# Wider down-products, more low parts on GpSimd, and a new order of the last units in a one-core ViT layer

## The edit

Units are counted 0 to 17 over both chunks. Wide down-products were in units 9 to 13 (tiles 2 and 3); now units 5, 6, 7 of the first chunk and unit 14 have them as well, with a second fold at the end of the first chunk, and units from 5 on have a bank per tile. GpSimd made the low parts of steps 18 to 27; now it makes those of steps 10 to 15 and 18 to 33. The spreads of steps 30 and 31 stand behind the down-products of their turn, and the weighing of step 31 one turn later. The down-products of unit 17 go step by step over the tiles, where they went tile by tile.

```diff
-NARROW = 2 * UNITS - 4
+WIDE = tuple(range(UNITS - 4, UNITS - 1)) + tuple(range(UNITS, 2 * UNITS - 3))
+FOLDS = (UNITS - 1, 2 * UNITS - 3)
+POOLED = tuple(range(HC - 8, HC - 2)) + tuple(range(HC, 2 * HC - 2))
...
-            if u >= UNITS:
-                return bank[2 * (u % 2) + t - CHUNKS[-1][0]], 0
-            return bank[u % 2], (t - CHUNKS[u // UNITS][0]) * D
+            k = t - CHUNKS[u // UNITS][0]
+            if u >= WIDE[0]:
+                return bank[2 * (u % 2) + k], 0
+            return bank[u % 2], k * D
+
+        def by_pool(i):
+
+            return i in POOLED
...
-            return UNITS <= u < NARROW and not stacks(t)
+            return u in WIDE and not stacks(t)
...
-            exponentials(1)
...
-            for i in range(HC, 2 * NARROW):
-                low(i)
+            for c in range(len(CHUNKS)):
+                if c == 1:
+                    exponentials(c)
+                for i in POOLED:
+                    if steps[i][0] == c:
+                        low(i)
...
-                if u == NARROW:
-                    full = slice(CHUNKS[-1][0], CHUNKS[-1][-1])
+                if u in FOLDS:
+                    full = slice(CHUNKS[c][0], CHUNKS[c][1] + 1)
                     v.tensor_tensor(h2_s[:, full, :], h2_s[:, full, :], h2_both[:, 1, full, :], ALU.add).then_inc(folded, 1)
...
-                if i < NS and rest_of(i) is not None:
+                if i < NS and rest_of(i) in (0, 1, 2):
                     weigh(i)
+                if i - 1 < NS and rest_of(i - 1) == 3:
+                    weigh(i - 1)
...
-                if 1 <= i <= HC or 2 * NARROW < i <= NS:
+                if 1 <= i <= NS and not by_pool(i - 1):
                     low(i - 1)
...
+            def last_down():
+
+                u = 2 * UNITS - 1
+                pe.wait_ge(taken, taken_by(u - 2))
+                for i in (2 * u, 2 * u + 1):
+                    pe.wait_ge(gmh_done, i + 1)
+                    pe.wait_ge(*low_made(i))
+                    r, j, opens, ends = i % RING, steps[i][1], i == 2 * u, i == 2 * u + 1
+                    for t in tile_order(1):
+                        n = TT[t][1]
+                        b, at = unit_bank(u, t)
+                        acc = b[:n, at:at + D]
+                        high, low = (gmhl[:, r, cols(1, t)] for cols in (high_cols, low_cols))
+                        mm(acc, high, w2_hl[:, j, 0, :], start=opens, stop=False)
+                        mm(acc, high, w2_hl[:, j, 1, :], start=False, stop=False)
+                        last = mm(acc, low, w2_hl[:, j, 0, :], start=False, stop=ends)
+                        if ends and t != tile_order(1)[-1]:
+                            last.then_inc(unit_done, 1)
+                last.then_inc(down_done, 1)
...
-                if i < NS and rest_of(i) in (0, 1, 2):
+                if i < NS and rest_of(i) in (0, 1):
+                    spread(i)
+                if i > DOWN_LAG and (i - DOWN_LAG) % 2 and i < NS + DOWN_LAG - 1:
+                    down((i - DOWN_LAG) // 2)
+                if i < NS and rest_of(i) == 2:
                     spread(i)
                 if i - 1 < NS and rest_of(i - 1) == 3:
                     spread(i - 1)
-                if i > DOWN_LAG and (i - DOWN_LAG) % 2:
-                    down((i - DOWN_LAG) // 2)
...
+            last_down()
```

More of the change, by code:

```diff
@@ L270, in unit_bank @@
                 return bank[4 + u % 2], 0
-            if u >= UNITS:
-                return bank[2 * (u % 2) + t - CHUNKS[-1][0]], 0
-            return bank[u % 2], (t - CHUNKS[u // UNITS][0]) * D
+            k = t - CHUNKS[u // UNITS][0]
[4 more added lines that the diff above has]
+            return i in POOLED
         def low_made(i):
-            if HC <= i < 2 * NARROW:
-                return gml_pool, i - HC + 1
-            return gml_done, i + 1 if i < HC else i + 1 - (2 * NARROW - HC)
+            return gml_pool if by_pool(i) else gml_done, sum(by_pool(k) == by_pool(i) for k in range(i + 1))
         def wide(u, t):
-            return UNITS <= u < NARROW and not stacks(t)
+            return u in WIDE and not stacks(t)
         def spread_bank(r, w):
@@ L478, in low @@
                 whole = ge[:, i % GE_RING] if r is None else gm[:, r % 2]
-                for run in (ts[:-1], ts[-1:]):
+                for run in ((ts[:-1], ts[-1:]) if stacks(ts[-1]) else (ts,)):
                     src = slice(high_cols(c, run[0]).start, high_cols(c, run[-1]).stop)
@@ L893, in take @@
                 dve.wait_ge(ghl_ready, 3 * c + 1)
-                if u == UNITS:
+                if u == WIDE[0]:
                     dve.wait_ge(second_blank, 1)
@@ L897, in take @@
                     dve.wait_ge(taken, taken_by(u - 1))
-                if u == NARROW:
-                    full = slice(CHUNKS[-1][0], CHUNKS[-1][-1])
+                if u in FOLDS:
+                    full = slice(CHUNKS[c][0], CHUNKS[c][1] + 1)
                     v.tensor_tensor(h2_s[:, full, :], h2_s[:, full, :], h2_both[:, 1, full, :], ALU.add).then_inc(folded, 1)
-                    dve.wait_ge(folded, 1)
+                    dve.wait_ge(folded, c + 1)
                 for k, t in enumerate(order):
@@ L1183, in down @@
                     pe.wait_ge(taken, taken_by(u - 2))
+                if u == WIDE[0]:
+                    pe.wait_ge(gm_done, 2)
                 if u == UNITS:
                     pe.wait_ge(dl_ready, 2)
-                    pe.wait_ge(gm_done, 2)
                 if u in (2 * UNITS - 5, 2 * UNITS - 4):
@@ L1198, in down @@
                     opens = True
-                    if k == REST:
+                    if k == REST and not wide(u, t):
                         width, rows = (2 * n, both) if stacked(u, t) else (n, acc)
@@ L1207, in down @@
                             mm(b[:n, :2 * D], high, w2_hl[:, j, :, :], start=opens, stop=False)
+                            if k == REST and opens:
+                                mm(acc, gT[:, s:s + n], b2_hl[:, :], start=False, stop=False)
                             last = mm(acc, low, w2_hl[:, j, 0, :], start=False, stop=ends)
```

## The program it belongs to

```python
logits = jnp.einsum('bne,ef->bnf', x, router_w) + router_b
probs = jax.nn.softmax(logits, axis=-1)
topk_probs, topk_idx = jax.lax.top_k(probs, TOP_K)          # TOP_K = 2 of 8 experts
gates = gates.at[jnp.arange(T)[:, None], flat_idx].add(flat_w)
for e in range(NUM_EXPERTS):                                 # 8 experts, hidden width 288
    h = jax.nn.gelu(flat_x @ w1[e] + b1[e], approximate=False)
    y = h @ w2[e] + b2[e]
    out = out + y * gates[:, e:e + 1]
```

## Where the time went without the edit

| | before |
|---|---|
| median of 3 runs | 104.98 us (104.88 to 105.14) |
| profiled execution | 104.99 us, span 103.2 us, granted clock 1.0 |
| TensorE busy | 97.6 us, 95% |
| VectorE busy | 77.2 us, 75% |
| ScalarE busy | 60.4 us, 59% |
| GpSimd busy | 47.4 us, 46% |
| low part of 256 columns (mean of one, from 55 us on) | VectorE L873 426 ns, GpSimd L482 743 ns |
| low part of 64 columns (the same) | VectorE L873 215 ns, GpSimd L482 325 ns |
| take of 192 and of 384 columns, 128 rows (the same) | 408 ns and 612 ns, L887 |
| TensorE busy 80 to 85, 85 to 90, 90 to 95 us | 5.00, 4.26, 5.00 us |
| VectorE busy in the same stretches | 2.67, 4.82, 4.21 us |
| GpSimd busy in the same stretches | 2.65, 0.38, 0.00 us |

### Profiler output for the unedited kernel

The page is one execution under the profiler, slowest core; times in us unless marked ns, Lnnn a source line. Parts: engine busy times, 40 slices in busy tenths (PEclk is TensorE's granted clock), DMA queues, the critical chain, the costliest instruction groups (busy, mean ns, idle before and its releaser), DMA issues. The chain is left out here.

```text
span 103.2 us, 2149 instructions
## 1 busy us (share of the span) xinstructions
PE 97.6 (95%) x722; PEld 88.6 (86%) x722; DVE 77.2 (75%) x233; ACT 60.4 (59%) x142; POOL 47.4 (46%) x70
## 2 busy tenths in 40 slices
PE   5999999999999999999999999999999998899970
PEld 2389987988988998879899999999998997899970
DVE  3008899769699949999997894996277649979990
ACT  1401497798988879927689943655544664264100
POOL 7400034277779699599373000595777460000000
PEclk9999999999999999999999999999999999999999
DMA  2999999990000000000000000000110000000003
GB/s 31 381 401 410 335 369 402 395 349 12 0 3 10 0 0 0 0 3 0 6 0 0 0 0 6 3 0 0 38 38 6 0 0 3 0 0 0 0 6 95
DMA packets 4275, 8.53 MB, mean 83 GB/s; under 512 B 506, under 2 KB 1959, under 8 KB 4264
## 3 DMA queue, kind: packets, MB, share of 16 engines
q1 hardware_dynamic: 3656, 7.49, 20.1%
q10 hardware_dynamic: 576, 0.88, 2.5%
q0 software_dynamic: 32, 0.02, 0.1%
HBM read 7.94 MB, written 0.44 MB: 81 GB/s over the span
## 5 line engine op out<-in xcount | busy, mean ns | idle before, releaser
L632 ACT ACTIVATE x_s<-bank,pk 128x256 f32<-128x256 f32 (+1 forms) x36 | 17.9, 496 | 20.4 <-PE bank L1004 20.1
L887 DVE SCALAR_TENSOR_TENSOR h_both<-bank,gt,h_both 128x192 f32<-128x192 f32 (+2 forms) x47 | 19.7, 453 | 4.7 <-PE bank L1219 2.0
L1004 PE MATMUL bank<-xth,w_h 128*128 128x256 f32 (+1 forms) x72 | 21.8, 309 | 0.1
L1004 PE MATMUL bank<-xtl,w_h 128*128 128x256 f32 (+1 forms) x72 | 20.1, 295 | 0.0
L646 ACT ACTIVATE gmhl<-x_s 128x256 fp32r<-128x256 f32 (+1 forms) x36 | 15.5, 436 | 0.4 <-DVE x_s L862 0.4
L1210 PE MATMUL bank<-w_hl,gmhl 128*128 128x192 f32 (+1 forms) x54 | 14.8, 274 | 0.1
L1211 PE MATMUL bank<-w_hl,gmhl 128*128 128x192 f32 (+1 forms) x54 | 14.8, 274 | 0.0
L1212 PE MATMUL bank<-w_hl,gmhl 128*128 128x192 f32 (+1 forms) x54 | 14.8, 273 | 0.0
L1004 PEld LDWEIGHTS bank<-xth,w_h 128*128 128x128 f32 x72 | 13.6, 188 | 1.0 <-ACT x_s L632 0.6
L873 DVE TENSOR_TENSOR gmhl<-x_s,gmhl 128x256 fp32r<-128x256 f32 (+1 forms) x34 | 11.8, 374 | 3.3 <-ACT gmhl L646 3.3
L1004 PEld LDWEIGHTS bank<-xtl,w_h 128*128 128x128 f32 x72 | 13.6, 188 | 0.0
(11 more groups left out here) (146 smaller groups left out, 232.1 us busy)
## 6 DMA issues: line engine op xcount, KB each, us to landing
stage<-w SPq DMA_DIRECT2D x6, 384.0 KB, 9.5
stage<-w SPq DMA_DIRECT2D x6, 288.0 KB, 12.3
x_s<-xt SPq DMA_DIRECT2D x3, 384.0 KB, 6.4
win_s<-win SPq DMA_DIRECT2D x1, 768.0 KB, 8.3
x_s<-xt SPq DMA_DIRECT2D x3, 192.0 KB, 4.8
tokw_s<-tokw ACTq DMA_DIRECT2D x1, 384.0 KB, 5.0
tokw_s<-tokw ACTq DMA_DIRECT2D x1, 288.0 KB, 4.0
out<-h_both SPq DMA_DIRECT2D x3, 96.0 KB, 1.7
```

Of the source, the lines that this page charges most:

```text
L632: nc.scalar.activation(ge[:, i % GE_RING, :w], bank[6 + i % 2][:, :w], ACT.Gelu, bias=par_s[:, P_B1 + j:P_B1 + j + 1]).then_inc(gelu_done, 1)
L887: return v.scalar_tensor_tensor(acc, src, gt[:n, t, e:e + 1], acc, ALU.mult, ALU.add)
L1004: last = mm(dst, a, b, start=start and k == 0, stop=stop and k == len(terms) - 1)
```

## On the chip

The kernel needs nearly the same time, 0.5% more.

| | before | after |
|---|---|---|
| median of 16 runs each | 104.94 us (104.67 to 105.35) | 105.47 us (105.25 to 106.07) |
| profiled execution | 104.99 us, span 103.2 us | 105.95 us, span 104.1 us |
| TensorE busy | 97.6 us, x722 | 97.5 us, x706 |
| VectorE busy | 77.2 us, x233 | 76.0 us, x216 |
| GpSimd busy | 47.4 us, x70 | 58.2 us, x88 |

The ratio of after to before is 1.005 (95% interval 1.0034 to 1.0067): slower by about 0.5 us, where 1.7 us less was forecast.

What follows compares the result with a forecast made beforehand. TensorE was taken to bound the experts' stage; 0.7 (wide products) + 1.0 (stall at the spread) + 0.27 (last unit) - 0.25 (latecomers) = 1.7 us less, giving 103.2 us, 102.5 to 104.2 us in 8 of 10 cases.

Steps and rivals of the forecast that it cites:

- TensorE as the bound up to the last matmul: Experts' stage from 47 us: TensorE all but gapless, so a shorter list shortens the kernel if nobody comes late.
- latecomers: Near the end: unit 16 waiting 0.1 to 0.2 us for GpSimd, crowded last takes adding 0.1 us; 0.25 us deducted.
- the wide products: Down-products of four more units: 16 narrow triples become wide pairs, 0.29 for 0.34 us each, saving about 0.7 us.
- the stall at the spread: Spread of step 31, waiting for unit 12's take, then unit 13 waiting for the weighing: 1.0 of 1.17 us regained.
- The added GpSimd parts fit into its idle time: Low parts moved to GpSimd fit its idle time of more than 1.2 us per step; no separate gain given.
- GpSimd's longer low parts as the way to a slower kernel: Twelve low parts, 0.32 to 0.43 us longer each, exposed to ScalarE and TensorE: 4.5 us, ending at 107.8 us.
- The last unit step by step: Unit 17's down-products, ordered by step, need the last low part a microsecond later, saving 0.27 us.
- The wait for GpSimd's last low part: Unit 16 waits 0.1 to 0.2 us for step 33's low part, 1.07 us on GpSimd for VectorE's 0.64.

Runs made afterwards that it cites:

- the mended kernel: Changed kernel with w2's last low part made at turn 15 and the second fold back ahead of a narrow unit 14: 104.53 us, ratio 0.9958 to the kernel before.

## Looking back

### Why the prediction was wrong

**The main cause.** The kernel became slower (105.47 against 104.94 us, ratio 1.005) because it now waits for VectorE in two places, 1.0 us in the middle and 0.64 us at the end, and this is more than the 1.15 us gained elsewhere. In the middle, unit 7 waits for the last low part of w2, which stands in VectorE's list behind the take of unit 5; it had about 0.5 us of slack before. At the end, a fold of 0.55 us now stands behind VectorE's last wait for ScalarE, in the chain that finishes last, and a low part ahead of it takes 0.96 us for 0.54. With the low part of w2 made earlier and the fold put back ahead of a narrow unit 14, and all else changed, the kernel took 104.53 against 105.01 us, ratio 0.9958 (0.9931 to 0.9986).

**The step that failed: TensorE as the bound up to the last matmul, and nothing for what VectorE has to do more.** The forecast held that what shortens TensorE's list shortens the kernel as long as nobody comes late, and allowed 0.25 us for latecomers, all of it at the end. It counted what the wide products save on TensorE and not that a wide take costs VectorE 1.06 instead of 0.66 us for two tiles, nor where the folds stand. It looked for slack on TensorE's side and on GpSimd's, but never asked what else TensorE gets from VectorE in the same stretch. Of the 2.2 us between the forecast (1.7 us less) and the result (0.5 us more), 1.0 us is the stall ahead of unit 7, about 0.66 us the end (0.64 us longer, where 0.02 us less was forecast), 0.44 us the stall at the spread and 0.1 us the wide products.

**The wide products' saving on TensorE: right.** The forecast gave 0.7 us for 16 wide pairs. The stretches with units 5 and 6, with 7 and 8, and with unit 14 are 0.37, 0.11 and 0.11 us shorter, 0.59 us together. But the 0.37 us lie ahead of the stall of unit 7, which takes them back: a sooner TensorE waits longer there.

**"The added GpSimd parts fit into its idle time": true and beside the point.** GpSimd was free. But its low part of step 15 ran beside a VectorE operation that then took 0.62 us instead of 0.18, and 0.36 us of idle time followed soon after. With the low parts of steps 10 to 15 back on VectorE both were gone, the delay of unit 7 fell from 0.99 to 0.36 us, and the kernel took 104.90 against 105.07 us. The forecast named GpSimd's longer low parts as the way to a slower kernel, by latency on TensorE and ScalarE, at 4.5 us. That did not come; the loss came by way of VectorE and was a ninth of it.

**The stall at the spread: the gain was half, and its cause another.** The forecast gave 1.0 us to two things together, the down-product ahead of the spread and two low parts fewer on VectorE. The stretch is 0.56 us shorter. With the old order put back and the low parts left on GpSimd it is 0.86 us shorter: the old stall was VectorE's lateness, the moved low parts cured it alone, and the new order costs 0.3 us. The forecast had the take of unit 12 start and end over a microsecond earlier; counted from the start of unit 12 it starts 1.08 us earlier (0.68 for 1.76 us) but ends only 0.87 us earlier (2.80 for 3.67), since it lasts 2.12 us for 1.91. The weighing behind it was to be done just before unit 13 needs it; it is done 0.15 us before unit 13 starts, and that is 0.3 us late.

**The last unit step by step: no value.** The forecast gave 0.27 us. TensorE did save it (unit 17 starts 0.12 us behind unit 16, before it was 0.38), but the end is VectorE's: its takes run back to back and end 1.03 us behind the last matmul. Before, they ended 0.53 us behind it, also back to back, so the rows of before already said that TensorE's tail was not the limit.

**The wait for GpSimd's last low part: 0.41 us for a forecast 0.1 to 0.2, and off the path.** With the low parts of steps 32 and 33 on VectorE the wait is gone, and the last take ends only 0.15 us nearer to unit 15; the ratio is 0.0014 lower, less than the runs can tell apart.

**Left open.** Why VectorE idles for 0.36 us ahead of the take of unit 5 in the kernels where GpSimd makes the low part of step 15. No run left unit 5 alone narrow, so the 0.4 us of its wide take are read from the traces. And the mended kernel is 0.45 us faster than before, not 1.7: the traces name 0.22 us left ahead of unit 7, the weighings at 0.3 us each, and VectorE's end, still 0.24 us longer than before, as what stands between, but no run took them all away together.

### What to carry to other kernels

An engine busy 75% of the span can still set the time wherever its list has a piece of work that the bound engine needs: before a change lengthens such a list, or puts work beside it, go through what stands behind the added work and read from the trace how early each piece is done. Give preparation work, such as the low part of a weight, a place in idle time well ahead of its use. And when a stall disappears after a change of several parts, undo the reordering alone before crediting it.

### What the runs showed of the hardware

A VectorE `tensor_tensor` with both inputs in SBUF is stretched while GpSimd subtracts from SBUF to SBUF: 24 columns took 0.62 us beside GpSimd's 256-column subtraction and 0.18 us with it removed; at the end, a low part of VectorE took 0.96 us for 0.54 beside GpSimd's, which itself took 1.20 us where 1.02 is usual. The Trainium skill states such a rule in "SBUF — State Buffer", section "Who interferes with whom": a VectorE instruction with two SBUF inputs contends with a GpSimd instruction that reads SBUF. By that rule takes, which read one input from PSUM, should not be touched, and the trace agrees: a wide take (76.37 us after) took 0.62 us with GpSimd's subtraction beside it, against a mean of 0.61 before. The rule alone does not say by how much: beside GpSimd's `pow` of 24 columns, which reads SBUF as well and lasts 4.2 us, the same 24-column VectorE operation took 0.18 us and a low part of w2 its usual 0.75. What I had not expected is how small the stretched operation can be and still matter, since the whole chain behind it moves.

The stall of unit 7 was the same to within 0.01 us in four kernels profiled on different runs (0.99, 0.99, 0.99, 0.98 us), while the start of unit 5, behind the stage of the loads, moved by up to 0.84 us between kernels with nearly the same list before it. Differences between marks say more than times from the start.
